# A decoder block on eight cores: x at the head of two queues, shared zero fills, two weight pieces by halves, new orders

**Profiler page.** How to read it: one execution, slowest core, us unless ns; L and a number is a source line. 1 busy time by engine, 2 the same in 40 slices (tenths; PEclk the granted TensorE clock), 3 DMA queues, 4 the chain that set the end, 5 groups by cost and what they waited for, 6 DMA issues and landing times.

```text
span 148.1 us, 2543 instructions; the slowest of 8 cores (142.8 to 148.1 us)
## 1 busy us (share of the span) xinstructions
PE 131.1 (89%) x820; PEld 118.9 (80%) x820; DVE 97.2 (66%) x265; ACT 103.3 (70%) x269; POOL 92.7 (63%) x92
## 2 busy tenths in 40 slices
PE   3405799999999989999998889987999999999992
PEld 3404699998898889999997779975888888888882
DVE  0049747887999798998747878887359833324232
ACT  3022759989999999988869999998788982231000
POOL 7329205699652659989886454199977099685000
PEclk9965559999999999988889999999999999888899
DMA  3993480011920040674565000004662614700011
GB/s 83 245 291 159 146 279 0 4 55 35 304 111 4 2 133 9 174 253 144 166 214 189 7 0 0 4 0 142 193 232 39 243 24 129 277 2 0 4 35 35
DMA packets 5197, 16.17 MB, mean 109 GB/s; under 512 B 832, under 2 KB 1344, under 8 KB 5184
## 3 DMA queue, kind: packets, MB, share of 16 engines
q1 hardware_dynamic: 4896, 15.75, 32.7%
q10 hardware_dynamic: 288, 0.26, 0.8%
HBM read 15.74 MB, written 0.26 MB: 108 GB/s over the span
## 4 chain that ended last, share of the span: by engine, by line
PE 59%; ACT 26%; DMA 6%; DVE 5%; issue 3%; POOL 0%; ACTq 0%
PE ps L217 19%; PE ps L219 18%; PE ps L218 18%; ACT prob L549 12%; DMA xres<-x 6%; ACT oT_hi L300 4%; ACT pT_hi L303 4%; ACT slots_hi L355 3%; PE ps L1036 1%; DVE z L708 1%; ACT v_hi L303 1%; PE ps L931 1%; DVE oT_lo L311 1%; PE ps L982 1%; DVE zT_lo L316 1%
## 5 line engine op out<-in xcount | busy, mean ns | idle before, releaser
L367 POOL TENSOR_TENSOR slots_lo<-stage,slots_hi 128x512 fp32r<-128x512 f32 x48 | 60.6, 1293 | 18.3 <-ACT slots_hi L355 18.3
L355 ACT ACTIVATE slots_hi<-stage 128x1024 fp32r<-128x1024 f32 x27 | 28.6, 1058 | 11.8 <-DMA stage<-weights 11.5
L450 POOL TENSOR_TENSOR prob<-prob,rsum 128x512 f32<-128x512 f32 x16 | 16.6, 1040 | 18.4 <-DVE rsum L693 18.4
L549 ACT ACTIVATE prob<-ps,nmin 128x128 f32<-128x128 f32 x64 | 22.9, 392 | 1.0 <-DVE nmin L684 0.9
L804 DVE SCALAR_TENSOR_TENSOR xres<-ps,wse,xres 128x256 f32<-128x256 f32 x16 | 7.7, 484 | 14.6 <-PE ps L219 14.3
L217 PE MATMUL ps<-zT_lo,slots_hi 128*128 128x256 f32 x48 | 15.3, 319 | 0.9 <-DVE zT_lo L316 0.9
L217 PE MATMUL ps<-slots_lo,q_hi 128*128 128x512 f32 (+1 forms) x40 | 15.6, 391 | 0.0
L218 PE MATMUL ps<-slots_hi,q_hi 128*128 128x512 f32 (+1 forms) x40 | 15.5, 389 | 0.0
L219 PE MATMUL ps<-slots_hi,q_lo 128*128 128x512 f32 (+1 forms) x40 | 15.5, 388 | 0.0
L218 PE MATMUL ps<-zT_hi,slots_hi 128*128 128x256 f32 x48 | 15.1, 314 | 0.0
L219 PE MATMUL ps<-zT_hi,slots_lo 128*128 128x256 f32 x48 | 15.0, 313 | 0.0
(11 more groups left out here) (117 smaller groups left out, 385.1 us busy)
## 6 DMA issues: line engine op xcount, KB each, us to landing
stage<-weights SPq DMA_DIRECT2D x27, 512.0 KB, 3.8
prob<-weights SPq DMA_DIRECT2D x2, 512.0 KB, 10.9
xres<-x ACTq DMA_DIRECT2D x2, 128.0 KB, 7.5
stage<-ctxT SPq DMA_DIRECT2D x1, 256.0 KB, 2.6
out<-xres SPq DMA_DIRECT2D x2, 128.0 KB, 1.7
graw<-wgate SPq DMA_DIRECT2D x1, 10.0 KB, 3.7
gbias<-bgate SPq DMA_DIRECT2D x1, 5.0 KB, 3.9
```

Of the source, the lines that this page charges most:

```text
L355: nc.scalar.activation(piece_target(name)[0], staged(name), ACT.Copy).then_inc(w_hi, 1)
L367: e.tensor_tensor(lo, src, hi.bitcast(F32), ALU.subtract).then_inc(w_lo[who], 1)
L450: nc.gpsimd.tensor_tensor(pr, pr, rsum[:, s % 2, r].unsqueeze(2).broadcast_to([P, HP, P]), ALU.mult).then_inc(prob_done, 1)
L549: e = nc.scalar.activation(prob[:, s % 2, n, :], bank(f"S {s} {h}")[:, i * P:(i + 1) * P], ACT.Exp, bias=nmin[:, s % 2, n:n + 1], scale=-1 ...
```

**Starting point.**

| | before |
|---|---|
| time, median of 3 runs | 148.89 us (147.78 to 152.09) |
| profiled execution: its own time | 149.91 us |
| its span (first to last instruction, slowest core) | 148.1 us |
| spans of all cores | 142.8 to 148.1 us |
| mean granted TensorE clock, median of die 0 / die 1 | 0.926 / 0.990 |
| busy: TensorE matmul | 131.1 us (89%) |
| busy: ScalarE, VectorE, GpSimd | 103.3, 97.2, 92.7 us |
| chain that ended last, by engine | TensorE 59%, ScalarE 26%, DMA 6%, VectorE 5% |

**Reference program.**

```python
x = x + attn(layernorm(x), Wq, Wk, Wv, Wr)              # causal: -50 above the diagonal
x = x + xattn(layernorm(x), ctx, ctx, w_q, w_k, w_v, w_o)
x = x + ffn(layernorm(x), w_in, w_out, w1, w2, wg, we, gb, eb)
# ffn: swiglu(f @ w_in.T) @ w_out.T + sum_e w_se[:, e] * (swiglu(f @ w1.T) @ w2[e].T), top 2 of 4 in the better group
```

**Patch.** x[0] is loaded ahead of the weights on the queue of the weights, x[1] alone on ScalarE's. The first weight piece is loaded in two halves of its columns, and the first two are split into hi and lo by halves. The eight zero fills are shared: three on ScalarE, two on VectorE, three on GpSimd, which builds the identity first and the masks only after the first two roots. The order of pieces, stages, slots, banks and units is another on every engine. The helpers also get parameters for splitting on other engines, but the lists HI_DVE, NORMS_DVE and SUMS_DVE are empty and every hi part stays on ScalarE.

```diff
 @block.sync
-            load("wq l")
+            sp.dma_start(xres[:, 0, :], x[0]).then_inc(x_in[0], 16)
+            load("wq l/0")
+            load("wq l/1")
             load("wk l")
 @block.gpsimd
+            nc.gpsimd.memset(zero[:], 0.0).then_inc(zeroed, 1)
             nc.gpsimd.memset(ident[:], 0.0).then_inc(zeroed, 1)
-            (mask, earlier, mhalf, three affine_selects, then ident is released with consts)
+            (affine_select of ident, then_inc(ident_done, 1); mhalf)
+            for i in ZERO_POOL:                                  # 0, 1, 2
+                nc.gpsimd.memset(zero_part(i).bitcast(F32), 0.0).then_inc(k_zero, 1)
-            zero_k(0); zero_k(1); zero_k(2)
             root(0, 0)
             root(0, 1)
-            zero_k(3) ... zero_k(7)
+            masks()
-            piece_lo(pool, "pool", "wv u", 0)
+            piece_lo(pool, "pool", "wv u 0")
 @block.scalar
-            for t in range(T):
-                act.dma_start(xres[:, t, :], x[t]).then_inc(x_in[t], 16)
+            act.dma_start(xres[:, 1, :], x[1]).then_inc(x_in[1], 16)
             act.preload_act_table(ACT.Exp)
+            act.wait_ge(zeroed, 1)
+            for i in ZERO_ACT:                                   # 3, 4, 5
+                nc.scalar.activation(part, zero[:]...broadcast_to(part.shape), ACT.Copy).then_inc(k_zero, 1)
-            piece_hi(act, "wq l")
-            hi_parts(act, "z 0 1")
-            piece_hi(act, "wk l")
-            hi_parts(act, "z 0 0")
-            piece_hi(act, "wq u", "wk u")
+            hi_parts(act, "z 0 0")
+            piece_hi(act, "act", "wq l/0")
+            hi_parts(act, "z 0 1")
+            piece_hi(act, "act", "wq l/1", "wk l/0")
             hi_parts(act, "q 0 0")
+            piece_hi(act, "act", "wk l/1")
+            hi_parts(act, "q 0 1")
+            piece_hi(act, "act", "wq u")
             ...
 @block.vector
-            dve.wait_ge(consts, 4)
+            for i in ZERO_DVE:                                   # 6, 7
+                nc.vector.memset(zero_part(i).bitcast(F32), 0.0).then_inc(k_zero, 1)
             stats(0, 0)
             stats(0, 1)
             norm(0, 0)
             norm(0, 1)
-            piece_lo(dve, "dve", "wq l")
-            lo_parts(dve, "z 0 1", "z 0 0")
-            piece_lo(dve, "dve", "wk l")
+            lo_parts(dve, "z 0 0")
+            piece_lo(dve, "dve", "wq l/0")
+            lo_parts(dve, "z 0 1")
+            piece_lo(dve, "dve", "wq l/1")
+            piece_lo(dve, "dve", "wk l/0")
             ...
 @block.tensor
-            pe.wait_ge(consts, 4)
+            pe.wait_ge(ident_done, 1)
-            warm(7)
+            warm(8)
             row_transposes(0, 0)
+            warm(2)
             row_transposes(0, 1)
-            warm(3)
+            warm(4)
             qk("q", 0, 0)
+            qk("q", 0, 1)
             qk("k", 0, 0)
             qk("k", 0, 1)
+            qk("q", 0, 3)
+            scores(2, 0)
+            scores(0, 0)
             ...
-SLOT = {"wq l": 0, "wk l": 1, "wq u": 2, "wk u": 3, "wv l": 4, "wv u": 5, "wr u": 1, "wr l": 6, ...}
+SLOT = {"wq l": 0, "wk l": 1, "wq u": 0, "wk u": 2, "wv u": 1, "wv l": 3, "wr l": 4, "wr u": 0, ...}
```

More of the change, by code:

```diff
@@ L114 @@
 GATES_EXP = [0, 1]
-GATES_DONE = [1, 0]
-KZ = 8
+GATES_DONE = [0, 1]
+SPLIT = ["wq l", "wk l"]
+SECOND_LOADS = ["wq l/1"]
 SPARE = 7
@@ L236, in wait_projected, with wait_hi, wait_normalised @@
             eng.wait_ge(proj_mm, PROJECTED.index(f"{s} {c}") + 1)
-        def hi_count(name):
-            return sum(2 if n[0] in BY_HEAD else 1 for n in HI[:HI.index(name) + 1])
+        def wait_hi(eng, name, head=1):
+            if name in HI_DVE:
+                eng.wait_ge(unit_hi["dve"], HI_DVE.index(name) + 1)
+                return
+            before = HI_ACT[:HI_ACT.index(name)]
+            eng.wait_ge(unit_hi["act"], sum(2 if n[0] in BY_HEAD else 1 for n in before) + (1 + head if name[0] in BY_HEAD else 1))
+        def wait_normalised(eng, s, c):
+            who = "pool" if f"{s} {c}" in NORMS_POOL else "dve"
+            eng.wait_ge(prob_done[who], (NORMS_POOL if who == "pool" else NORMS_DVE).index(f"{s} {c}") + 1)
         def wait_unit(eng, name):
@@ L282, in unit_target, with zero_part @@
             assert False
+        def zero_part(i):
+            n = PAIRS // 4
+            return kz[i % 2][:, i // 2 * n:(i // 2 + 1) * n, :, :]
         def head_target(name, h):
@@ L296, in hi_parts, with hi_part_dve @@
                     if name.startswith("k 0"):
-                        act.wait_ge(k_zero, KZ // 2 * (int(name.split()[2]) // 2 + 1))
+                        act.wait_ge(k_zero, len(ZERO_ACT + ZERO_DVE + ZERO_POOL))
                     for h in range(2):
                         (hi, _), src = head_target(name, h)
-                        nc.scalar.activation(hi, src, ACT.Copy).then_inc(unit_hi, 1)
+                        nc.scalar.activation(hi, src, ACT.Copy).then_inc(unit_hi["act"], 1)
                 else:
                     (hi, _), src, scale = unit_target(name)
-                    nc.scalar.activation(hi, src, ACT.Copy, scale=scale).then_inc(unit_hi, 1)
+                    nc.scalar.activation(hi, src, ACT.Copy, scale=scale).then_inc(unit_hi["act"], 1)
+        def hi_part_dve(dve, name):
+            (hi, _), src, scale = unit_target(name)
+            wait_mm(dve, name)
+            if scale == 1.0:
+                i = nc.vector.tensor_copy(hi, src)
+            else:
+                i = nc.vector.tensor_scalar(hi, src, scale, None, ALU.mult)
+            i.then_inc(unit_hi["dve"], 1)
         def lo_parts(dve, *names):
@@ L321, in before_in_stage, with columns @@
         def before_in_stage(name):
-            return [n for n in PIECES[:PIECES.index(name)] if STAGE[n] == STAGE[name]]
+            pieces = list(STAGE)
+            return [n for n in pieces[:pieces.index(name)] if STAGE[n] == STAGE[name]]
         def before_in_slot(name):
-            return [n for n in PIECE_HI[:PIECE_HI.index(name)] if n != "ctx" and SLOT[n] == SLOT[name]]
+            pieces = list(SLOT)
+            return [n for n in pieces[:pieces.index(name)] if SLOT[n] == SLOT[name]]
+        def columns(name, *aps):
+            if "/" not in name:
+                return list(aps)
+            half = slice(int(name[-1]) * HC // 2, (int(name[-1]) + 1) * HC // 2)
+            return [ap.rearrange("p (k n) -> p k n", k=KT)[:, :, half] for ap in aps]
         def staged(name):
@@ L337, in weight, with lo_steps @@
             return [t[:, SLOT[name], :].rearrange("p (a n) -> p a n", a=a) for t in slots]
-        def wait_piece(eng, name):
[L341 to L344, removed]
-        def piece_hi(act, *names):
-            for name in names:
-                act.wait_ge(stage_in[STAGE[name]], 16 * (len(before_in_stage(name)) + 1))
-                if name != "ctx" and before_in_slot(name):
-                    old = before_in_slot(name)[-1]
+        def lo_steps(name):
+            if "/" in name:
+                return [name]
+            return [f"{name}/{i}" for i in range(2)] if name in SPLIT else [f"{name} {i}" for i in range(parts(name))]
@@ new lines, in parts, with piece_hi @@
+        def parts(name):
+            return 1 if name == "ctx" else HALVES
+        def wait_piece(eng, name):
+            for who, order in (("dve", LO_DVE), ("pool", LO_POOL)):
+                mine = [order.index(s) for s in lo_steps(name) if s in order]
+                if mine:
+                    eng.wait_ge(w_lo[who], max(mine) + 1)
+        def piece_hi(eng, who, *names):
+            for name in names:
+                piece = name.split("/")[0]
+                if name in SECOND_LOADS:
+                    eng.wait_ge(second_in, 16 * (SECOND_LOADS.index(name) + 1))
+                else:
+                    eng.wait_ge(stage_in[STAGE[piece]], 16 * (len(before_in_stage(piece)) + 1))
+                if name != "ctx" and not name.endswith("/1") and before_in_slot(piece):
+                    old = before_in_slot(piece)[-1]
@@ L351, in piece_hi @@
                     if old in PROJECTS:
-                        act.wait_ge(proj_mm, max(PROJECTED.index(n) for n in PROJECTS[old]) + 1)
+                        eng.wait_ge(proj_mm, max(PROJECTED.index(n) for n in PROJECTS[old]) + 1)
                     else:
-                        act.wait_ge(unit_mm, max(UNITS.index(n) for n in USERS[old]) + 1)
-                nc.scalar.activation(piece_target(name)[0], staged(name), ACT.Copy).then_inc(w_hi, 1)
-        def piece_lo(eng, who, name, half=None):
-            eng.wait_ge(w_hi, PIECE_HI.index(name) + 1)
-            hi, lo = piece_target(name)
-            src = staged(name)
-            if half is not None:
-                n = src.shape[1] // HALVES
-                part = slice(half * n, (half + 1) * n)
-                hi, lo, src = hi[:, part], lo[:, part], src[:, part]
```

(245 more changed lines are left out.)

340 lines of the change are left out of this document (124 added, 216 removed), and 64 rows, old and new, of tables (BANK, FREED, HI, HI_ACT).

**Outcome.** Faster: a run takes 5.6% less time than it did.

| | before | after |
|---|---|---|
| time, median | 148.89 us | 140.17 us (139.25 to 140.61) |
| ratio, with 95% interval | | 0.944 (0.934 to 0.955) |
| profiled execution: its own time | 149.91 us | 139.94 us |
| span, slowest core | 148.1 us | 138.2 us |
| spans of all cores | 142.8 to 148.1 us | 136.4 to 138.2 us |

Faster by 5.6%. Of 148.89 us that is 148.89 x 0.0559 = 8.3 us. The ratios, and the times given with the experiments, leave disturbed runs out on both sides: of the four runs of before taken with the new kernel 147.78 and 148.89 us count, while the median of all four is 150.49 us.

What follows compares the result with a forecast made beforehand. The prediction took the kernel's start to be bound by the arrival of x; 148.9 us less 6.3 for the earlier first projection and 1 for the clock gave 141.6 us, range 138.5 to 145.5.

Steps and rivals of the forecast that it cites:

- The start sets the end: Whole kernel: time taken off the start, 6.3 us, should arrive at the end unless a later stage waits anew.
- x: Start: halves of x at the heads of two queues, 256 KB in about 2 us, landing at 4 us instead of 9.64.
- The norm: VectorE's norm at the start: loses its 1.91 us stretch with six of eight fills elsewhere; norms end near 6.6 us.
- The first projection: First projection matmul on TensorE: held by fill-in matmuls to about 9.7 us instead of 16.05, 6.3 us earlier.
- The clock: TensorE, 16 to 20 us: clock stays up, saving about 2 us; VectorE takes part back, 1 us counted.
- The orders: New orders later in the kernel: worth nothing either way in the sum.
- VectorE's four splits: VectorE at the first projection: four 1.2 us splits, then q and k, take back part of the clock's 2 us.
- The slower side: Second layer: ScalarE and GpSimd wait for old weights, TensorE starves, 152 us; slower by over 2% given 0.04.

**Why the prediction came out, and which of its terms were off.**

The main cause of the measured gain of 5.6% (8.3 us) is that the first projection begins at 8.80 us instead of 16.05 us, and this takes two parts of the change together: x must land early, and GpSimd's zero fills must be out of the way of VectorE's norm. These two alone, in the kernel before, brought the first projection to 10.48 to 12.16 us and 4.7 us of gain. The rest of the start, down to 8.34 to 8.80 us on the eight cores, is left to the halved weight pieces, to where ScalarE takes the last transposed norm, and to the fills on other engines, which weren't tried apart.

- **The start sets the end.** The forecast said that what is taken off the start arrives at the end. With x put back behind the weights, and the first piece loaded whole again, the first projection went back to 13.07 to 14.65 us and the new kernel lost all but 1.7 of its 8.3 us (ratio 0.988). Over the six kernels that move it, the latest first projection of the eight cores came forward by 1.8, 2.9, 3.2, 4.3, 7.0 and 7.65 us, and 1.7, 1.9, 4.6, 4.7, 5.4 and 8.3 us arrived: the order is the same, but it isn't one for one.
- **x.** It was estimated at 4 us; VectorE took its halves at 3.42 and 4.17 us. The sum behind the estimate is off: 256 KB at 254 GB/s are 1.03 us, not 2. From issue to landing the two halves took 2.6 and 2.8 us, so the right 4 us are in part luck. Before, x stood beside the weights and got little of the transfers: by 9.66 us the profile's stretches had moved some 1.9 MB (4 us at 100, 4 at 254, 1.66 at 288 GB/s), of which 0.26 MB, 14%, was x. The DMA queues of the two kernels (packets, MB, share of 16 engines), before and then after:

```profile
q1 hardware_dynamic: 4896, 15.75, 32.7%
q10 hardware_dynamic: 288, 0.26, 0.8%
```

```profile
q1 hardware_dynamic: 5440, 15.88, 37.9%
q10 hardware_dynamic: 144, 0.13, 0.3%
```

  ScalarE's queue, q10, has packets of 0.9 KB on average (0.26 MB / 288), the other of 3.2 KB. The Trainium skill, DMA: Bandwidth & Descriptors, section "Queues, rings and completion order", says that each DMA engine takes turns between the queues that it has work for, packet by packet. A small share for the queue with small packets agrees with that. Whether the packets that the profile counts are the ones meant there, and whether their size is the reason, no run here shows.
- **The norm.** The forecast took the norm's 1.91 us, against 0.41 us by itself, to be the work of GpSimd's fills, and counted on losing it. That was right, and in the new kernel both norms took 0.41 us; but it counted six of the eight fills on other engines where there are five, and it did not see that with x early the cost of the fills grows. With x first alone the two norms took 5.10 us on seven of eight cores and the time fell by only 1.3% (0.987); when GpSimd also held five fills back until both norms were done, it fell by 3.2% (0.968). In the new kernel, all fills back on GpSimd cost 2.5 points (0.969 against 0.944). So the shared fills carry far more than the forecast gave them, and the early x far less by itself; the forecast of the start could hold because the change has both. The Trainium skill, SBUF — State Buffer, section "Who interferes with whom", says that VectorE in its two-port modes, which `tensor_scalar` can enter, and GpSimd share a pair of ports, and that whichever issues first holds it for its whole instruction while the other is blocked. The traces agree that the norm, a TENSOR_SCALAR, is held up by GpSimd's fills. They differ in how long: not through one fill, but through two (1.90 us) or five (4.79 us).
- **The first projection.** It was put at 9.7 us and came at 8.80 us. On the slowest core the norms ended 0.5 us earlier than forecast (6.07 us against 6.6). The other 0.4 us come from a path that the forecast had wrong: it let the fill-in matmuls hold the first projection, but the two sets between and behind the transposes took 0.61 and 1.06 us at a clock of 1.00 and were over by 7.6 us. What TensorE then waited for, 1.22 us long, was the first half of the first weight piece: ScalarE got it at 7.01 us and copied the last of the transposed norm only behind it, and VectorE split both. On five of the eight cores the first projection waited for VectorE's split (0.53 to 1.29 us), on three of these after ScalarE had waited for the piece; on the other three cores the fill-in matmuls ran up to the first projection.
- **The clock.** It stayed up as forecast, at 1.00 from 16 to 20 us, with 30 matmuls in place of 18. The 1 us counted for it is not borne out by itself: with more fill-in matmuls in the old kernel, and the same late start, 26 matmuls fitted there on the slowest core, against 21 on a core of before that began as early, and the time moved by 0.4%, with an interval that includes no change. The clock still fell on six of its eight cores, so this bounds the term and doesn't measure it. The forecast also took the clock before to be 1.00 behind the start; on the core it read it was 0.86 from 60 to 80 us and 0.90 from 120 to 148 us.
- **The orders.** "Worth nothing either way" is the step that missed. With the new start and the old orders the ratio was 0.964, with the new orders 0.944: about 2.9 us (148.89 x 0.0195), though the two intervals overlap at their edges and the plain times differ by 1.6 us only. With the old orders ScalarE took the first q at 14.97 us, behind four weight pieces, against 10.51 us, and TensorE had 12 matmuls from 8 to 12 us on the slowest core, against 27. The prediction held VectorE's four splits to be the limit of this stretch, though the first of them was done before it (13.08 us, 1.21 us long), and looked for no wait of ScalarE's; the old order has one. The new orders lead by 4.6 us at the first exponential and by 1.3 us at the last one, so most of what they win early isn't kept. How much of the final difference comes from here and how much from later reorderings stays open: the parts of the orders weren't tried apart.
- **The slower side.** The fear was that a tighter use of slots makes ScalarE and GpSimd wait for old weights and starves TensorE in the second layer. The kernel didn't get slower, but waits of this kind are there: the chain that ended last runs through GpSimd's weight splits (5.17 us from 49.09 us) and the load behind them (6.31 us from 54.28 us), and from 60 to 80 us TensorE was busy 17.43 of 20 us, where before it was busy all the time at a clock of 0.86. With 129 matmuls there against 131 it cost next to nothing against the kernel before. Whether the slots, the staging buffers or the orders make these waits wasn't tried.

That the total came within 1.4 us of the measured time is in part luck, as two misses went opposite ways. The forecast had 7.3 us for the start and the clock together and nothing for the orders. With the new start and old orders the latest core began 7.0 us earlier (9.44 against 16.45 us) and 5.4 us arrived; the new orders account for the other 2.9 us of the 8.3, by the ratios.

**What to carry to other kernels.**

When an input waits in the chain of a start, bring it to the head of a queue, and then look at once at what the earlier arrival will run into: here the norm met fills that had cost it 1.5 us and now cost it more than 4, and over half of the gain (1.9 against 4.7 us) was lost until they moved. A single wait that keeps one engine's unhurried fills out of another's critical instruction was worth 1.9% here. And look at whether the engines that work in order are lined up behind weights that are still on their way: with the old orders 5.4 of the 7.0 us of the start arrived.

**What the runs showed of the hardware.**

- A VectorE TENSOR_SCALAR of 128x256 that takes 0.41 us alone took 1.90 or 4.79 us when it started 0.09 us behind the first of five back-to-back GpSimd fills of 0.95 us. It ended early in the third fill or behind the fifth, on different cores of the same run, and when it was in the third, that fill took 1.09 us. What decides between the two isn't known.
- A granted clock of 1.00 doesn't always mean short matmuls. In the kernel before, cores 4 to 7 show 1.00 from 16 to 20 us, but core 7 did 17 matmuls in 3.64 us, 0.21 us apart, as core 1 on the other die did at 0.50 (stretch, with the busy time of each engine, the clock, the DMA share and GB/s):

```profile
16.00:20.00 4.00, 3.64 (x17) 3.65 (x18) 3.75 (x5) 2.42 (x4) 0.14 (x1) 1.00 0.62 179
```

  Both had idled over 5 us ahead of the first transposes. In the new kernel, at 1.00, matmuls of this shape lie 0.12 us apart. The spacing of the matmuls is the surer reading here.
